# A scan block and two expert layers on one core: gathers issued further ahead, a reordered front of the scan, one-hots made on three engines

**Profile.** One profiled execution on the slowest core, in us unless ns is written; L12 is line 12 of the kernel. 1 busy time (PEld: TensorE's weight loads), 2 busy tenths in 40 slices (PEclk: granted clock), 3 DMA queues, 4 the chain that ended last, 5 costly groups with the idle time before them and its releaser, 6 DMA issues.

```text
span 772.8 us, 14364 instructions
## 1 busy us (share of the span) xinstructions
PE 659.2 (85%) x4481; PEld 459.2 (59%) x4493; DVE 538.8 (70%) x1293; ACT 484.4 (63%) x1217; POOL 391.4 (51%) x388
## 2 busy tenths in 40 slices
PE   4895897997997977989988599999999959899891
PEld 2453443544444424779987376667666636799791
DVE  4585798897997993845544678777767747645455
ACT  4758887795895865247655356766666552376560
POOL 4905799788787882074775121022221001547770
PEclk9996799998999998999999589999999979999996
DMA  7800000000000002011112200000000020111115
GB/s 173 247 1 0 1 0 1 0 1 1 1 0 2 0 1 110 1 49 33 52 53 64 84 1 2 1 2 2 1 2 1 2 83 27 32 35 50 52 50 170
DMA packets 24850, 26.84 MB, mean 35 GB/s; under 512 B 5605, under 2 KB 17434, under 8 KB 24778
## 3 DMA queue, kind: packets, MB, share of 16 engines
q1 hardware_dynamic: 20458, 17.29, 7.5%
q0 software_dynamic: 4320, 8.64, 3.8%
HBM read 16.48 MB, written 9.44 MB: 34 GB/s over the span
## 4 chain that ended last, share of the span: by engine, by line
PE 44%; DVE 15%; DMA 3%; issue 2%; ACT 2%; POOL 1%; DVEq 0%; SPq 0%; POOLq 0%
PE banks L753 8%; PE banks L762 8%; PE banks L1093 7%; PE banks L1126 3%; PE banks L1819 3%; PE banks L1107 3%; PE banks L1098 2%; DMA arena<-results 1%; DVE X L657 1%; PE banks L681 1%; DMA arena<-rows_x,trow 1%; DVE arena L556 1%; DVE conv L1610 1%; DVE st_six L280 1%; PE banks L1114 1%
## 5 line engine op out<-in xcount | busy, mean ns | idle before, releaser
L1308 POOL TENSOR_TENSOR conv<-conv,bcr 128x512 f32<-128x512 f32 x128 | 160.2, 1276 | 31.3 <-DVE conv L1610 29.2
L1610 DVE TENSOR_TENSOR_SCAN conv<-decay,banks 128x512 f32<-128x512 f32 x128 | 149.4, 1202 | 18.3 <-PE banks L1819 8.9
L1819 PE MATMUL banks<-conv,ident 128*128 128x512 f32 x256 | 142.8, 641 | 15.3 <-DVE xnT L1617 10.5
L853 ACT ACTIVATE arena<-banks,ngm 128x128 f32<-128x128 f32 (+1 forms) x256 | 86.6, 422 | 69.4 <-DVE ngm L923 69.4
L449 POOL DMA_INDIRECT arena<-rows_x,trow x64 | 63.6, 993 | 65.1 <-DVE trow L580 46.2
L418 ACT ACTIVATE conv<-banks,arena 128x128 f32<-128x128 f32 x240 | 68.4, 368 | 38.3 <-PE banks L753 37.4
L1434 ACT ACTIVATE decay<-arena,Am 128x510 f32<-128x510 f32 x128 | 84.7, 711 | 0.3 <-DVE Am L1633 0.3
L762 PE MATMUL banks<-we,conv 128*128 (+1 forms) x624 | 84.1, 278 | 0.7 <-ACT conv L418 0.7
L455 POOL DMA_INDIRECT results<-arena,trow x64 | 65.2, 1020 | 36.2 <-DVE arena L610 18.1
L1023 POOL TENSOR_SCALAR arena<-arena,own 128x256 f32<-128x256 f32 x28 | 25.3, 920 | 111.0 <-ACT arena L879 111.0
L762 PEld LDWEIGHTS banks<-we,conv 128*128 128x128 f32 x624 | 77.2, 194 | 1.2 <-ACT conv L418 1.1
(11 more groups left out here) (255 smaller groups left out, 1246.0 us busy)
## 6 DMA issues: line engine op xcount, KB each, us to landing
rows_x<-D SPq DMA_DIRECT2D x16, 256.0 KB, 2.4
arena<-results SPq DMA_DIRECT2D x8, 512.0 KB, 6.9
we<-in_L_ffn_We SPq DMA_DIRECT2D x1, 2048.0 KB
we<-in_L_ffn_We SPq DMA_DIRECT2D x8, 256.0 KB
X<-in_L_attn_a_x SPq DMA_DIRECT2D x4, 256.0 KB, 3.7
arena<-rows_x,trow POOLq DMA_INDIRECT x64, 2.6
results<-arena,trow POOLq DMA_INDIRECT x64, 2.3
out<-X SPq DMA_DIRECT2D x4, 256.0 KB, 2.3
```

The costliest lines, as they stand in the source:

```text
L853: last = nc.scalar.activation(PR[:, t % 2, j, at:at + kw], score_bank(t, j)[:, at:at + kw], ACT.Exp, bias=ngm[:, t % 2, h, qt, w:w + 1])
L1308: nc.gpsimd.tensor_tensor(hst[:, u, :], hst[:, u, :], Csb[:, i % 2, :], ALU.mult).then_inc(m3_hc, 1)
L1610: nc.vector.tensor_tensor_scan(hst[:, u, :], decay[:, u, :, :].rearrange("p b t -> p (b t)"), src[:], 0.0, ALU.mult, ALU.add).then_inc(m3_ ...
L1819: nc.tensor.matmul(bank[4 + h][:], ident[:], hst[:, u, :], start=(m == 0 and u < 2), stop=(m == NP - 1 and u >= 2)).then_inc(m3_ns, 1)
```

**Timings so far.**

| what | us |
|---|---|
| time, median of 3 runs (771.52 to 775.38) | 774.4 |
| profiled execution, own time | 774.61 |
| profiled execution, span | 772.8 |
| PE busy | 659.2 |
| DVE busy | 538.8 |
| ACT busy | 484.4 |
| POOL busy | 391.4 |

**Reference program.**

```python
# x: (8, 256, 128); four blocks in a row, each with a residual
x = x + scan_block(_layernorm(x))     # in-projection, 4-tap causal conv + silu, dt = softplus(W_dt x + b_dt),
                                      # B and C, h = h*exp(A dt) + x*B*dt over time (16 states), y = sum(h*C) + D x,
                                      # times silu(z), out-projection
x = x + ffn(_layernorm(x))
x = x + attention(_layernorm(x))      # 16 heads of 8, causal
x = x + ffn(_layernorm(x))

def ffn(x):                           # 2048 tokens, 8 experts, 2 of them for each token
    gates = softmax(relu(x @ Wr1 + br1) @ Wr2 + br2)
    tg, ti = top_k(gates, 2); tg = softmax(tg / 2)
    out = silu(x @ Ws1 + bs1) @ Ws2 + bs2                 # shared part
    for e in range(8):
        out += sum(tg * (ti == e)) * (silu(x @ We1[e] + be1[e]) @ We2[e] + be2[e])
    return out
```

**Modification.** In both feed-forward blocks the Silu table is loaded after the copies of xT; the two weighted copies of the block one-hots are made by ScalarE and GpSimd, and no longer by VectorE; `trow` is computed ahead of the additions of the first two shared chunks and of most of the block arithmetic; the addition of the third shared chunk stands within the result loop and has a bank of its own; the fourth shared chunk's first layer stands at tiles 12 to 15, before at 1 to 4; and 19 gathers, before 16, stand ahead of the first scatter. In the scan the front is reordered on four engines, and GpSimd's two inputs of chunk 1 move into the groups of the scan.

```diff
-        NB, UB, WR = NQ + NE - 1, 16, 4
+        NB, UB, WR, AHEAD = NQ + NE - 1, 16, 4, 3
+        LAST = 3 * WR
+        def sum_bank(c):
+            return bank[(4, 5, 7, 6)[c]]
@@ ffn_scalar
-            table(ACT.Silu)
             for c in (range(0, NCH, 2) if k else (NCH - 1,)):
                 ln_rows(a, ln, c, f["st"])
             for c in range(NCH):
                 ... copy of xT
+            table(ACT.Silu)
-            for c in range(NCH - 1):
+            for c in range(2):
                 for b in range(NI):
                     shared(c, b)
+            a.wait_ge(f["nx"], 2 + k * RUN["nx"])
+            nc.scalar.activation(inb_id[:, :, 0, :], inb, ACT.Copy, scale=p32[:, 0:1]).then_inc(f["nx"], 1)
+            for b in range(NI):
+                shared(2, b)
...
-                if 1 <= n <= NI:
-                    shared(NCH - 1, n - 1)
+                if LAST <= n < LAST + NI:
+                    shared(NCH - 1, n - LAST)
@@ ffn_pool
+            p.wait_ge(f["nx"], 2 + k * RUN["nx"])
+            nc.gpsimd.tensor_tensor(inb_id[:, :, 1, :], inb, bcast(iota_b[:, 1:2 * NT + 1], NQ), ALU.mult)\
+                .then_inc(f["nx"], 1)
             for n in range(UB):
                 gather(n)
+            for n in range(UB, UB + AHEAD):
+                gather(n)
             for n in range(NQ):
                 scatter(n)
-                if n + UB < NQ:
-                    gather(n + UB)
+                if n + UB + AHEAD < NQ:
+                    gather(n + UB + AHEAD)
@@ ffn_vector
-            v.wait_ge(f["nx"], 2 + k * RUN["nx"])
-            nc.vector.tensor_scalar(inb_id[:, :, 0, :], inb, p32[:, 0:1], None, ALU.mult).then_inc(f["nx"], 1)
-            nc.vector.tensor_tensor(inb_id[:, :, 1, :], inb, bcast(iota_b[:, 1:2 * NT + 1], NQ), ALU.mult)\
-                .then_inc(f["nx"], 1)
...
-            add_shared(0)
-            add_shared(1)
...
             then(nc.vector.tensor_scalar(endb[:], endb[:], float(3 << 22), None, ALU.add))
+            v.wait_ge(f["ic"], (k + 1) * RUN["ic"])
+            nc.vector.tensor_scalar(trow[:], bank[6][:, 0:NQ], -1.0, 0.0, ALU.add, ALU.max).then_inc(f["tr_i"], 1)
+
+            add_shared(0)
+            add_shared(1)
...
-            v.wait_ge(f["ic"], (k + 1) * RUN["ic"])
-            nc.vector.tensor_scalar(trow[:], bank[6][:, 0:NQ], -1.0, 0.0, ALU.add, ALU.max).then_inc(f["tr_i"], 1)
...
-            add_shared(2)
...
             for n in range(NB):
                 result(n)
...
+                if n == 2 * WR:
+                    add_shared(2)
@@ ffn_tensor
-            pe.wait_ge(f["x"], 3 + k * RUN["x"])
+            pe.wait_ge(f["x"], 2 + k * RUN["x"])
...
-                if 1 <= n <= NI:
-                    shared1(NCH - 1, (n - 1,))
+                if LAST <= n < LAST + NI:
+                    shared1(NCH - 1, (n - LAST,))
@@ scan, GpSimd
-            for c in range(2):
-                for h in range(2):
-                    step_size(c, h)
-                for h in range(2):
-                    step_input(c, h)
+            for h in range(2):
+                step_size(0, h)
+            for h in range(2):
+                step_input(0, h)
+            for h in range(2):
+                step_size(1, h)
             for g in range(NG2):
-                c, q = 2 + (g - 1) // 4, (g - 1) % 4
-                if g and c < NCH:
-                    (step_size if q < 2 else step_input)(c, q % 2)
+                c, m = g // NP + 1, g % NP
+                if c == 1 and m in (1, 3):
+                    step_input(c, m // 2)
+                if 1 < c < NCH and m in (1, 2):
+                    step_size(c, m - 1)
+                if 1 < c < NCH and m in (3, 4):
+                    step_input(c, m - 3)
@@ scan, ScalarE (and the copies of dtx at m 5, 6, before at 4, 5)
             x_silu(1)
+            x_silu(2)
             dt_relu(0)
-            x_silu(2)
+            x_silu(3)
             dt_relu(1)
-            x_silu(3)
             dt_exp(0)
             dt_exp(1)
             dt_relu(2)
+            dt_exp(2)
             dt_relu(3)
-            dt_exp(2)
             dt_exp(3)
@@ scan, VectorE
             taps(0)
             taps(1)
+            taps(2)
+            taps(3)
             dt_folded(0)
-            taps(2)
             dt_folded(1)
-            taps(3)
             bc_split(0)
+            dt_folded(2)
             bc_split(1)
-            dt_folded(2)
             dt_folded(3)
@@ scan, TensorE
+            x_in(0)
             pe.wait_ge(ld_a, LOADED_A)
             ... transposes of the dt, B, C and out weights
-            x_in(0)
...
             dt_bc(1)
-            b_turned(0)
-            b_turned(1)
             dt_bc(2)
...
             dt_bc(3)
-            b_turned(2)
-            last = b_turned(3)
+            for c in range(NCH):
+                last = b_turned(c)
```

More of the change, by code:

```diff
@@ L561, in add_shared @@
                 v.wait_ge(f["l2"], c + 1 + k * RUN["l2"])
-                nc.vector.tensor_tensor(X[:, chunk(c), :], bank[4 + c % 2][:].rearrange("p (n c) -> p n c", c=C),
+                nc.vector.tensor_tensor(X[:, chunk(c), :], sum_bank(c)[:].rearrange("p (n c) -> p n c", c=C),
                                         X[:, chunk(c), :], ALU.add).then_inc(f["x"], 1)
-            add_shared(0)
-            add_shared(1)
             nc.vector.tensor_copy(coef[:, 0, :], cnt[:]).then_inc(f["g"], 1)
@@ L676, in shared1 @@
                 for b in bs:
+                    if c == NCH - 1 and b == 1:
+                        pe.wait_ge(f["x"], NCH - 1 + k * RUN["x"])
                     if c == NCH - 1 and b >= 2:
@@ L686, in shared2 @@
                 if c == NCH - 1:
-                    pe.wait_ge(f["by"], (k + 1) * RUN["by"])
-                elif c >= 2:
-                    pe.wait_ge(f["x"], c - 1 + k * RUN["x"])
+                    pe.wait_ge(f["tr_i"], (k + 1) * RUN["tr_i"])
                 for n in range(CT):
                     for b in range(NI):
-                        last = nc.tensor.matmul(bank[4 + c % 2][:, n * C:(n + 1) * C],
+                        last = nc.tensor.matmul(sum_bank(c)[:, n * C:(n + 1) * C],
                                                 hsT[c % 2][:, b, n * P:(n + 1) * P], w2[:, b, :],
@@ L1478, in _ @@
                 c_out(2 * g + 2)
-                if c < NCH - 1 and m in (4, 5):
-                    dtx_out(c + 1, m - 4)
+                if c < NCH - 1 and m in (5, 6):
+                    dtx_out(c + 1, m - 5)
                 decays(g + 1, 2)
@@ L1847, in _ @@
                     project_y(c - 1)
-                if c < NCH - 1 and m in (4, 5):
-                    turn_dtx(c + 1, m - 4)
+                if c < NCH - 1 and m in (5, 6):
+                    turn_dtx(c + 1, m - 5)
                 if more:
```

**After the run.** New time over old: 0.969, so faster.

The changed kernel took 749.98 us (median of 4 runs, 745.30 to 754.31), the kernel before 773.9 us (4 runs): ratio 0.969, 95% interval 0.962 to 0.976, 24 us less. The profiled execution is the fastest of the four: 745.3 us, its span 743.5 us. A granted clock is the share of TensorE's full speed that the profile shows as granted in a stretch: 1.00 is its upper level, 2.4 GHz, 0.50 its lower one, 1.2 GHz, and values between them are means over both.

The account below looks back on a forecast made before the run. The prediction took three touched places on the path to the end, with VectorE's idle time and TensorE's waits for gathers: 6 + 2 x (1.0 + 1.0 + 5.4) = 20.8 us, so 774.4 becomes 754 us, range 747 to 763.

Parts of the forecast that it names:

- The loops: Expert loop of both feed-forward blocks: TensorE's 5.4 us of waiting for gathers over eight tiles vanish, counted twice.
- The last gather: Expert loop: three gathers in GpSimd's idle time and the moved shared chunk bring it about 12 us forward, ahead of its tile.
- The front of the scan: Start of the scan: reordering closes VectorE's 6.69 us idle time before the first folded step size, about 6 us off.
- the way to a slower kernel: GpSimd's product stretches VectorE over 2 us per feed-forward, scan groups slow, loops gain nothing: about 780 us; slower by over 0.5%: 0.02.
- GpSimd's denser work early in the scan: Scan groups, in the slower case only: it sets a slower pace, 0.4 us in each of 32 groups.
- The table load in each feed-forward block's front: Front of both feed-forward blocks: the 1.28 us Silu table load, hidden behind the copies of xT, gives 1.0 us each.
- The start of each expert loop: Expert loop of both feed-forward blocks: it no longer waits for the third addition, 1.0 us each.
- the earlier `trow`: Feed-forward front: row numbers, made behind two additions and block arithmetic, come sooner, so the gathers start 1.4 us earlier.
- TensorE's slot products: Feed-forward front: they end at about 325.7 us whatever VectorE saves.

**Why the prediction was right, and which of its terms were not.**

The prediction was 754 us (747 to 763), 20.8 us less; measured were 749.98 us, 24 us less than 773.9. Two causes bring nearly all of the gain, about half each:

- In the two expert loops TensorE no longer waits for gathers. From first to last result they took 74.4 and 74.2 us instead of 79.95 and 80.04, 11.4 us together. With both loop parts put back they took 79.9 and 79.7 us, and the kernel 761.3 us.
- The scan starts and runs sooner. With all orders of the scan put back, its first scan started at 73.4 us instead of 65.2 to 68.8, the scan stage took 208.6 us instead of mostly 205.5, and the kernel took 761.4 us.

Step by step:

- The loops, predicted at 5.4 us each: measured 5.6 and 5.8. The mechanism was read rightly: GpSimd idled 7.5 us ahead of its first scatter, and then its pairs of scatter and gather (2.6 us) were slower than TensorE's tile (1.9 us), so that the last gathers came behind their tiles. The last gather was to come about 12 us forward; counted from the loop's first result it came 9.6 us forward, which was enough. In the kernel before, the transpose of the last gathered tile waited for its gather and began 2.6 us behind the gather's start at 397.36:

```profile
399.95 0.33 PE L743 MATMUL banks<-ident,arena 128*128 128x128 f32 x1 [0.37 <-DMA arena<-rows_x,trow]
```

In the changed kernel this transpose began 6.8 us behind the start of its gather, at 378.22, and did not wait.

- The prediction credited both parts of the loop's change together. The runs tell them apart: with 19 gathers ahead and the shared chunk left at tiles 1 to 4, the loops took 74.3 and 74.2 us, the whole gain; with the shared chunk moved and 16 gathers ahead they took 76.7 us, somewhat more than half of it. The two overlap, as both move the last gather forward against TensorE's need, and past that need nothing more is gained.
- The front of the scan, predicted at 6 us: the first scan started at 65.2 to 68.8 us, median 67.8, in five traces with the new front, and at 74.1 and 73.4 in two with the old one: 6 us. The 8.9 us between the two profiled executions overstate it, because the first in-projection ran in 1.98 us in the changed kernel's execution and in 3.78 us in others of the same instructions; in the two traces with the old front it took 3.6 and 3.5 us.
- The scan stage, for which the sum had no term (it only stood, with the opposite sign, in the way to a slower kernel, as GpSimd's denser work early in the scan): 208.7 and 208.6 us with the old placement of GpSimd's step sizes and inputs, mostly 205.5 with the new one. This is the step that failed: GpSimd's work early in the scan is in fact thinner. Before, eight groups in a row carried such an operation, and seven of them were 6.14 us apart; the changed kernel has two such groups among its first eight, and these eight took 49.0 to 50.1 us instead of 52.5 and 52.2. That the placement does this, and not another part of the scan's change, is read from the traces and was not undone by itself.
- The table load in each feed-forward block's front, predicted at 1.0 us. In the first block the rows of the layer norm do follow the root (of its variance) sooner, 0.43 us after its end instead of 1.52 in the chain that ended last. But from the scan's end to `inb`, the block one-hots from which the row numbers `trow` are made, the kernel before took 33.67 us, and six of seven traces with the table load moved took 33.2 to 33.9 (the seventh 31.98). The granted clock sorts them: over the 6 us from the last transposes on, in which TensorE makes the router's and the first shared products, it was 1.00 in the execution with 31.98 us, 0.55 in the five with 33.7 to 33.9, and 0.72 in the one with 33.2 as in the kernel before. At that equal clock, one trace each, the gain is 0.5 us. In the second block none is seen: from the last result of the first loop to the second `inb` the kernel before took 233.4 us, the seven others 232.2 to 236.4. That term was over-sized. The chain of the kernel before, with the table load (L289) between the root and the rows:

```profile
295.90 0.30 ACT st_sd L301
...
296.22 1.28 ACT L289
...
297.72 1.55 ACT D L319 x4
```

- The start of each expert loop, predicted at 1.0 us because TensorE no longer waits for the third shared addition. That wait of 0.95 us stood in the first block of the kernel before, and it went; but another wait of 0.9 us, for a copy of VectorE, stands near there in the changed kernel:

```profile
334.38 0.48 PE L743 MATMUL banks<-ident,arena 128*128 128x128 f32 x1 [0.95 <-DVE X L562]
```

From `trow` to the first result it took 11.1 and 10.6 us before, and 10.7 to 10.8 in the changed kernels, so this term brought 0.4 us in the first block and nothing in the second. Where it took 9.7 or 9.8 us, the granted clock between 4 and 10 us behind `trow` was 1.00; elsewhere it was 0.72, and 0.72 to 0.77 before. What did bring time from `inb` to the first result, 21.8 and 21.3 us before and 20.1 and 20.2 at the lower clock, is the earlier `trow`: 9.36 us behind `inb` instead of 10.67, 1.3 us in each block. The prediction had read it as 1.4 us and left it out of the sum.

- That TensorE's slot products would not end sooner whatever VectorE saves was right (9.25 us behind the start of `inb` in both profiled executions), and more than the prediction saw: VectorE saved nothing. Its second lane one-hot lasted 1.96 us beside GpSimd's product, otherwise 0.25 us; in both ways its last one-hot ended 8.1 us behind the start of `inb`, and the kernel with both copies on VectorE took 749.78 us. No gain shows from the part of the change that gives the copies away.

Together: 11.4 for the loops, 6 for the front of the scan, 3 for its groups and 2.8 from `inb` to the first result (1.7 and 1.1, at 20.1 and 20.2 us after) are 23 of the 24 us. That the forecast came within 4 us is in part luck: its two terms of 1.0 us in each block brought 1 us of the 4, and two effects outside the sum brought 3 and 2.6 us. What stays open is whether TensorE's first in-projection ahead of the transposes has a part of its own: with it put back the first scan started at 67.2 us, inside the spread of the others, while the kernel's median was 3.8 us higher at lower granted clocks.

**What to carry to other kernels.**

Where one queue alternates two kinds of work and its first stretch ends in a wait, fill that wait with as much of the work that the busy engine will need as there are free buffers; once the last of it arrives ahead of its use, a second measure for the same end brings nothing. Work handed from VectorE to GpSimd is only won when VectorE does not stall beside it: here VectorE gave 1.7 us away and stalled for 1.7, so read the longest of the neighbouring instructions, not only the median. And before a difference of a few microseconds between two traces is put down to an edit, look at the same stage, and the granted clock in it, in traces of other kernels that share its instructions.

**What the runs showed of the hardware.**

VectorE's 128x128 bf16 `tensor_scalar` took 1.96 us when it began at 304.09 us together with GpSimd's 128x1024 bf16 product of 1.90 us, and 0.245 us at the median of all; it ended 0.06 us behind GpSimd's, the one ahead of it took 0.25 us, and the 30 behind it ran at their usual pace. The Trainium skill, page "SBUF — State Buffer", section "SBUF: two separate sides", says that VectorE and GpSimd share a port pair that is "an exclusive lock, not a bandwidth split": a VectorE instruction in a mode that uses both ports, or a GpSimd instruction, holds it for its whole length while the other blocks. The trace agrees, with 1.96 us against 0.25. ScalarE's copy of the same size took 1.15 us in the same stretch; no run here has it without GpSimd's product beside it.

TensorE's speed differed between executions in the same stretch of the same instructions. At the front of the first feed-forward block the granted clock over 6 us was 1.00 in one execution, 0.72 in two and 0.55 in five, and the last transposes, the router's and the first shared products on the chain took 4.9 us at 1.00, 6.0 in the kernel before at 0.72 and 6.8 in the kernel with 16 gathers ahead at 0.55. At the start of the expert loops it was 1.00 or 0.72 with the same instructions, and the stretch from `trow` to the first result took 9.7 to 9.8 us or 10.7 to 10.8. At the front of the scan four matmuls with 128x512 outputs at 13.6 to 14.1 us took 1.98 us in two traces and 3.78 in three, after a wait of 1.6 us in all of them. That is about the ratio of the two levels, 2.4 and 1.2 GHz, but the granted clock there reads 1.00 in all five, so that the clock is the cause is an inference from the durations. The four runs of the changed kernel spread over 9 us in the order of their mean granted clocks.
